# LN1 and head-pair projections in another order in an eight-core transformer layer

**Trace summary.** The page is one execution under the profiler, slowest core; times in us unless marked ns, Lnnn a source line. Parts: engine busy times, 40 slices in busy tenths (PEclk is TensorE's granted clock), DMA queues, the critical chain, the costliest instruction groups (busy, mean ns, idle before and its releaser), DMA issues.

```text
span 2928.3 us, 54621 instructions; the slowest of 8 cores (2917.3 to 2928.3 us)
## 1 busy us (share of the span) xinstructions
PE 2466.1 (84%) x19764; PEld 1221.7 (42%) x19764; DVE 1397.9 (48%) x2755; ACT 1663.5 (57%) x1845; POOL 258.7 (9%) x247
## 2 busy tenths in 40 slices
PE   1788789999999777677767767999989888999998
PEld 1445445455555444344322223444444333444443
DVE  4445313333333232341276665666566665555552
ACT  3333699999999999899643332222222332444441
POOL 0000000000000000000000001333233332000000
PEclk9998899999999999999976668999999999999999
DMA  5222100000000232750133322444343334345431
GB/s 141 61 67 58 30 2 13 13 12 13 13 13 2 88 109 73 174 159 9 56 109 107 104 79 94 135 135 138 114 173 119 122 113 155 130 139 163 158 130 65
DMA packets 130070, 262.59 MB, mean 90 GB/s; under 512 B 41361, under 2 KB 74129, under 8 KB 129682
## 3 DMA queue, kind: packets, MB, share of 16 engines
q1 hardware_dynamic: 127362, 244.43, 25.5%
q0 software_dynamic: 2448, 14.68, 3.0%
HBM read 198.26 MB, written 75.50 MB: 93 GB/s over the span
## 4 chain that ended last, share of the span: by engine, by line
PE 62%; ACT 17%; DVE 10%; issue 8%; DMA 2%; ACTq 0%; DVEq 0%; SPq 0%; POOLq 0%
PE p L735 15%; ACT ptil L1299 13%; PE pwx L699 12%; PE acc L545 7%; PE pw L624 6%; PE sc L523 6%; PE pcx L714 4%; PE pg L470 4%; PE pf L470 4%; ACT hsb L1390 2%; PE pf L474 1%; DMA xra<-x 1%; DVE bnbuf L1013 1%; DVE bnbuf L1014 1%; ACT xn L1347 1%
## 5 line engine op out<-in xcount | busy, mean ns | idle before, releaser
L1299 ACT ACTIVATE ptil<-sc,negM 128x1024 bf16<-128x1024 f32 x1024 | 1056.6, 1133 | 37.6 <-PE sc L525 32.5
L699 PE MATMUL pwx<-xn,w1c 128*128 128x512 bf16 x2048 | 465.5, 380 | 40.4 <-DVE hsc L1126 39.7
L523 PE MATMUL sc<-qres,kres 64*128 64x512 bf16 x1024 | 393.9, 385 | 122.0 <-ACT ptil L1299 119.9
L545 PE MATMUL acc<-vres,ptil 128*128 128x65 bf16 x8192 | 434.2, 196 | 45.5 <-DVE atok L903 44.6
L735 PE MATMUL p<-w2q,xn 128*128 128x512 bf16 x2048 | 445.2, 380 | 0.0
L545 PEld LDWEIGHTS acc<-vres,ptil 128*128 128x128 bf16 x8192 | 311.2, 98 | 285.1 <-issue 285.0
L525 PE MATMUL sc<-qres,kres 64*128 64x512 bf16 x1024 | 401.6, 392 | 0.0
L1390 ACT ACTIVATE hsb<-pcx,convb_s 128x512 bf16<-128x512 f32 x256 | 161.4, 685 | 380.2 <-PE pcx L714 380.2
L385 POOL TENSOR_SCALAR diag<-ident,convw_s 128x128 bf16<-128x128 bf16 x192 | 236.3, 1246 | 1047.1 <-ACTq L208 602.4
L699 PEld LDWEIGHTS pwx<-xn,w1c 128*128 128x128 bf16 x2048 | 196.5, 98 | 294.6 <-issue 71.5
L735 PEld LDWEIGHTS p<-w2q,xn 128*128 128x128 bf16 x2048 | 200.7, 98 | 240.9 <-issue 2.2
(11 more groups left out here) (163 smaller groups left out, 2228.9 us busy)
## 6 DMA issues: line engine op xcount, KB each, us to landing
wst<-w1t SPq DMA_DIRECT2D x64, 512.0 KB, 4.7
wst<-w2t SPq DMA_DIRECT2D x64, 512.0 KB, 4.3
hs_sp<-hsb SPq DMA_DIRECT2D x64, 512.0 KB, 2.9
xn<-hs_sp SPq DMA_DIRECT2D x32, 1024.0 KB, 11.4
xra<-x SPq DMA_DIRECT2D x32, 512.0 KB, 3.5
xrb<-x SPq DMA_DIRECT2D x32, 512.0 KB, 4.2
x_sp<-x2t SPq DMA_DIRECT2D x32, 512.0 KB, 2.9
w1c<-w1qt_sp SPq DMA_DIRECT2D x64, 256.0 KB, 4.4
```

The costliest lines, as they stand in the source:

```text
L523: te.matmul(sc[:, 0:512], k.kres[0:64, kb:kb + 128], k.qres[0:64, qb:qb + 512], start=True, stop=True, tile_position=(0, 0))
L545: mm = te.matmul(k.acc[:, h * 512 + t * 65:h * 512 + (t + 1) * 65], P[:, h * 512 + t * 128:h * 512 + (t + 1) * 128], V[:, h * 65:(h + 1) * ...
L699: mm = te.matmul(k.pwx[n % 3][:], k.w1c[m % 4][:, kc * 128:(kc + 1) * 128], k.xn[s][:, kc * T + j * 512:kc * T + (j + 1) * 512], start=(kc ...
L1299: a.activation(k.ptil[G % 3][:], k.sc[G % 2][:], AF.Exp, bias=k.negM[:, pi:pi + 1], scale=1.0).then_inc(q["ex"], 1)
```

**Starting point.**

| what | value |
|---|---|
| median of 3 runs | 2936.73 us (2933.25 to 3034.71) |
| the profiled execution's own time | 2929.88 us |
| its span on the slowest core | 2928.3 us (cores 2917.3 to 2928.3) |
| granted TensorE clock, mean by core | 0.944 to 0.948 of full speed |
| TensorE matmuls busy | 2466.1 us, 84% |
| ScalarE busy | 1663.5 us, 57% |
| VectorE busy | 1397.9 us, 48% |
| GpSimd busy | 258.7 us, 9% |

**Computes.**

```python
# x: (16, 2048, 1024) f32, 16 heads of 64; per sequence
x = x + layernorm(attn(layernorm(x)))
x = x + layernorm(ffn(layernorm(x)))

def attn(h):
    q = h @ wq + bq; k = h @ wk; v = h @ wv + bv      # heads of 64
    q, k = rope(q, k)                                 # last 1024 of 2048 positions, in bf16
    out = softmax(q @ k.T / 8) @ v
    return out @ wo + bo

def ffn(h):                                           # hidden size 4096
    h = bit_linear(h, w1)                             # 8-bit rows, ternary weights
    h = silu(depthwise_conv1d(h, conv_w, conv_b))     # 3 taps over positions
    return bit_linear(h, w2)
```

**Change tried.** The first two pairs are projected within LN1 of sequence 0: after tiles 7, 11 and 15 TensorE does the six groups of the next 512 tokens for both, and the last six after LN1. `place` gives each group its number in the new order, and one semaphore (`g_ev`) counts all evictions, where `kq_ev` and `v_ev` did. Pairs 2 to 7 take sequence 1's LN1, three tiles in each pair, with the copies out of `ptr` three tiles behind the statistics (`lag`) where it was two; in LN1 of sequence 0 the lag stays two. The norm of a pair is done in the pair two later and its shift after group 9 there, with two buffers for the squares; the last two norms follow the last pair.

```diff
--- before.py
+++ after.py
@@ -26,6 +26,12 @@
 EPS = 1e-5
 RM = 1536.0
 ENGINES = 5
+
+
+def place(oc, gi):
+
+    kind, j = divmod(gi, 4)
+    return j * 6 + oc * 3 + kind if oc < 2 else oc * 12 + gi
 
...
@@ -110,7 +116,7 @@
     k.rot2 = sb(proj, "rot2", [128, 512], BF16)
     k.rt1 = sb(proj, "rt1", [128, 512], BF16)
     k.rt2 = sb(proj, "rt2", [128, 512], BF16)
-    k.sqb = sb(proj, "sqb", [128, 512], BF16)
+    k.sqb = [sb(proj, f"sqb{i}", [128, 512], BF16) for i in range(2)]
 
     st = ExitStack()
...
@@ -392,9 +398,12 @@
 
 
 def load_qkv(eng, k, u):
-    if u >= 2:
-        eng.wait_ge(k.sem["v_ev"] if u < OC + 2 else k.sem["f_ev"],
-                    4 * (u - 1) if u < OC + 2 else 12 * (u - 1 - OC))
+    if u >= OC + 2:
+        eng.wait_ge(k.sem["f_ev"], 12 * (u - 1 - OC))
+    elif u == 2:
+        eng.wait_ge(k.sem["g_ev"], place(0, 11) + 1)
+    elif u > 2:
+        eng.wait_ge(k.sem["g_ev"], place(u - 2, 11) + 1)
     eng.dma_start(k.wsb[u % 2][:], k.wqkv[u % OC]).then_inc(k.sem["wsb_ld"][u % 2], 16)
 
@@ -416,22 +425,30 @@
     te.wait_ge(k.sem["const"], 1)
     for t in range(NT128):
         tensor_ln1(te, k, t)
-    for oc in range(OC):
+        if t % 4 == 3 and t > 3:
+            for oc in range(2):
+                for kind in range(3):
+                    tensor_group(te, k, oc, kind * 4 + t // 4 - 1)
+    for oc in range(2):
+        for kind in range(3):
+            tensor_group(te, k, oc, kind * 4 + 3)
+    for oc in range(2, OC):
         for gi in range(12):
             tensor_group(te, k, oc, gi)
-            if gi in (2, 8) and oc > 0:
-                tensor_ln1(te, k, NT128 + 2 * oc - 2 + gi // 8)
-            if gi == 4 and oc > 0:
-                if oc > 1:
-                    te.wait_ge(k.sem["m_ok"], oc - 1)
-                tensor_norm(te, k, oc - 1, k.pn)
-        if oc > 0:
-            tensor_shift(te, k, oc - 1, k.pn)
-    te.wait_ge(k.sem["m_ok"], OC - 1)
-    tensor_norm(te, k, OC - 1, k.pn)
-    tensor_ln1(te, k, 2 * NT128 - 2)
+            slot = 3 * (oc - 2) + gi // 4
+            if gi % 4 == 2 and slot >= 3:
+                tensor_ln1(te, k, NT128 + slot - 3)
+            if gi == 4:
+                if oc > 2:
+                    te.wait_ge(k.sem["m_ok"], oc - 2)
+                tensor_norm(te, k, oc - 2, k.pn)
+            if gi == 9:
+                tensor_shift(te, k, oc - 2, k.pn)
     tensor_ln1(te, k, 2 * NT128 - 1)
-    tensor_shift(te, k, OC - 1, k.pn)
+    for u in (OC - 2, OC - 1):
+        te.wait_ge(k.sem["m_ok"], u)
+        tensor_norm(te, k, u, k.pn)
+        tensor_shift(te, k, u, k.pn)
     phase_end(te, k)
     phase_begin(te, k, 1)
@@ -480,16 +497,14 @@
 
 def tensor_group(te, k, oc, gi):
     q = k.sem
-    n = oc * 12 + gi
-    if n == 0:
-        te.wait_ge(q["ln1_ev0"], NT128)
-        te.wait_ge(q["ln1_ev1"], NT128)
+    n, j = place(oc, gi), gi % 4
+    if oc == 0 and gi < 4:
+        te.wait_ge(q["ln1_ev0"], 4 * j + 4)
+        te.wait_ge(q["ln1_ev1"], 4 * j + 4)
     if gi == 0:
         te.wait_ge(q["wsb_ld"][oc % 2], 16 * (oc // 2 + 1))
-    if gi < 4 and oc > 0:
-        te.wait_ge(q["v_ev"], 4 * oc - 3 + gi)
-    elif gi >= 4:
-        te.wait_ge(q["kq_ev"], 8 * oc + gi - 3)
+    if n >= 4:
+        te.wait_ge(q["g_ev"], n - 3)
     X3 = k.xn[0][:].rearrange("p (c n) -> p c n", n=T)
     for sub in range(4):
...
@@ -750,27 +765,29 @@
     o = Order(k.sem["vorder"])
     vector_const(v, k, o)
     for t in range(NT128 + 2):
-        vector_ln1(v, k, o, t, 0, NT128)
+        vector_ln1(v, k, o, t, 0, NT128, 2)
         if t == 5:
             vector_const2(v, k, o)
     for oc in range(OC):
         for j in range(2, 4):
-            v.wait_ge(k.sem["kq_ev"], 8 * oc + j + 1)
+            v.wait_ge(k.sem["g_ev"], place(oc, j) + 1)
             vector_rope(v, k, o, k.kres, oc, j)
-        if oc > 0:
-            vector_norm(v, k, oc - 1, k.pn)
-        vector_ln1(v, k, o, NT128 + 2 * oc, NT128, 2 * NT128)
+        if oc >= 2:
+            vector_ln1(v, k, o, NT128 + 3 * (oc - 2), NT128, 2 * NT128, 3)
         for j in range(2, 4):
-            v.wait_ge(k.sem["kq_ev"], 8 * oc + j + 5)
+            v.wait_ge(k.sem["g_ev"], place(oc, 4 + j) + 1)
             vector_rope(v, k, o, k.qres, oc, j)
+        if oc >= 2:
+            vector_ln1(v, k, o, NT128 + 3 * (oc - 2) + 1, NT128, 2 * NT128, 3)
+            vector_norm(v, k, oc - 2, k.pn)
+            vector_ln1(v, k, o, NT128 + 3 * (oc - 2) + 2, NT128, 2 * NT128, 3)
+            vector_shift(v, k, oc - 2, k.pn)
         vector_squares(v, k, oc)
-        vector_ln1(v, k, o, NT128 + 2 * oc + 1, NT128, 2 * NT128)
-        if oc > 0:
-            vector_shift(v, k, oc - 1, k.pn)
-    vector_norm(v, k, OC - 1, k.pn)
-    for t in (2 * NT128, 2 * NT128 + 1):
-        vector_ln1(v, k, o, t, NT128, 2 * NT128)
-    vector_shift(v, k, OC - 1, k.pn)
+    for t in (2 * NT128 + 2,):
+        vector_ln1(v, k, o, t, NT128, 2 * NT128, 3)
+    for u in (OC - 2, OC - 1):
+        vector_norm(v, k, u, k.pn)
+        vector_shift(v, k, u, k.pn)
     phase_end(v, k)
     phase_begin(v, k, 1)
...
@@ -828,9 +845,9 @@
         o.inc(v.reciprocal(k.stat[:, so + 2:so + 3], k.stat[:, so + 2:so + 3]))
         v.wait_ge(o.h, o.n)
         ln_shift(v, k, so, q["ln1_mb"])
-    if lo <= t - 2 < hi:
-        i, x = (t - 2) % NT128, k.xn[(t - 2) // NT128]
-        v.wait_ge(q["ln1_tp"], 2 * (t - 2) + 1)
+    if lo <= t - lag < hi:
+        i, x = (t - lag) % NT128, k.xn[(t - lag) // NT128]
+        v.wait_ge(q["ln1_tp"], 2 * (t - lag) + 1)
         v.tensor_copy(x[:].rearrange("p (c n) -> p c n", n=T)[:, 0:4, i * 128:(i + 1) * 128],
                       k.ptr[0][:].rearrange("p (c n) -> p c n", n=128)).then_inc(q["ln1_ev0"], 1)
@@ -853,10 +870,10 @@
 def vector_squares(v, k, u):
     q = k.sem
     oc = u % OC
-    if u > 0:
-        v.wait_ge(q["nb_mm"], u)
+    if u >= 2:
+        v.wait_ge(q["nb_mm"], u - 1)
     for base, buf in ((0, k.qres[:, oc * T:(oc + 1) * T]), (256, k.kres[:, oc * T:(oc + 1) * T])):
-        ins = v.tensor_tensor(k.sqb[:, base:base + 256], buf[:, 0:2048:8], buf[:, 0:2048:8],
+        ins = v.tensor_tensor(k.sqb[u % 2][:, base:base + 256], buf[:, 0:2048:8], buf[:, 0:2048:8],
                               op=OP.mult)
     ins.then_inc(q["rope"], 1)
@@ -1264,29 +1281,28 @@
     q = k.sem
     a.wait_ge(q["const"], 1)
     for t in range(NT128 + 2):
-        scalar_ln1(a, k, t, 0, NT128)
-    a.wait_ge(q["const"], 2)
-    for oc in range(OC):
+        scalar_ln1(a, k, t, 0, NT128, 2)
+        if t == 5:
+            a.wait_ge(q["const"], 2)
+        if t >= 9 and t % 4 == 1:
+            for oc in range(2):
+                for kind in range(3):
+                    scalar_group(a, k, oc, kind * 4 + t // 4 - 2)
+    for oc in range(2):
+        for kind in range(3):
+            scalar_group(a, k, oc, kind * 4 + 3)
+    for oc in range(2, OC):
         for gi in range(12):
-            kind, j = divmod(gi, 4)
-            cols = slice(oc * T + j * 512, oc * T + (j + 1) * 512)
-            n = oc * 12 + gi
-            a.wait_ge(q["g_mm"], n + 1)
-            if kind == 0:
-                a.activation(k.kres[:, cols], k.pg[n % 4][:], AF.Identity, scale=1.0, bias=0.0
-                             ).then_inc(q["kq_ev"], 1)
-            elif kind == 1:
-                a.activation(k.qres[:, cols], k.pg[n % 4][:], AF.Identity, scale=0.125,
-                             bias=k.bq_pre[:, oc:oc + 1]).then_inc(q["kq_ev"], 1)
-            else:
-                V = k.vres[:, (oc * NKT + j * 4) * 130:(oc * NKT + j * 4 + 4) * 130].rearrange(
-                    "p (t g c) -> p t g c", g=2, c=65)
-                a.copy(V[:, :, :, 0:64], k.pg[n % 4][:].rearrange("p (t g c) -> p t g c", g=2, c=64)
-                       ).then_inc(q["v_ev"], 1)
-            if gi in (3, 7):
-                scalar_ln1(a, k, NT128 + 2 * oc + gi // 4, NT128, 2 * NT128)
-    for t in (2 * NT128, 2 * NT128 + 1):
-        scalar_ln1(a, k, t, NT128, 2 * NT128)
+            scalar_group(a, k, oc, gi)
+            slot = 3 * (oc - 2)
+            if gi == 2 and oc > 2:
+                scalar_ln1(a, k, NT128 + slot - 1, NT128, 2 * NT128, 3)
+            if gi == 6:
+                scalar_ln1(a, k, NT128 + slot, NT128, 2 * NT128, 3)
+            if gi == 10:
+                scalar_ln1(a, k, NT128 + slot + 1, NT128, 2 * NT128, 3)
+    for t in (2 * NT128 + 1, 2 * NT128 + 2):
+        scalar_ln1(a, k, t, NT128, 2 * NT128, 3)
     phase_end(a, k)
     phase_begin(a, k, 1)
@@ -1310,7 +1326,26 @@
     phase_end(a, k)
 
 
-def scalar_ln1(a, k, t, lo, hi):
+def scalar_group(a, k, oc, gi):
+    q = k.sem
+    kind, j = divmod(gi, 4)
+    n = place(oc, gi)
+    cols = slice(oc * T + j * 512, oc * T + (j + 1) * 512)
+    a.wait_ge(q["g_mm"], n + 1)
+    if kind == 0:
+        a.activation(k.kres[:, cols], k.pg[n % 4][:], AF.Identity, scale=1.0, bias=0.0
+                     ).then_inc(q["g_ev"], 1)
+    elif kind == 1:
```

(24 more changed lines are left out.)

**Effect.** Change in run time: +0.61%.

| | before | changed |
|---|---|---|
| median | 2983.5 us (5 runs, from 2933.25) | 2952.88 us (5 runs, from 2950.57) |
| ratio to before, 95% interval | | 1.0061 [1.0037, 1.0085] |
| span of a core in the profiled execution, mean of 8 | 2924.3 us | 2946.6 us |
| first score matmul (end of the first phase), mean of 8 cores | 339.3 us | 362.0 us |
| the same on the core with the longest span | 337.7 us (core 2) | 364.8 us (core 0) |

Three of the five executions of the kernel before, and one of the changed kernel's, were slow ones, with a lower granted clock on some cores; they lift the median before (2936.73 us in the first three), and the ratio leaves them out, so the two medians aren't to be divided. The changed kernel is 0.6% slower, about 18 us. The first phase is 22.7 us longer and the span of a core 22.3 us, so all of the loss arises in the phase that the change touches.

What follows compares the result with a forecast made beforehand. No engine is full in the first stage; waits set it. 125 + 3 + 33 + 35 + 4 x 37.5 = 346 us against 331, the end 3 more: +18 us. Predicted 2952 us, range 2922 to 2975.

Steps and rivals of the forecast that it cites:

- the sum of the six pairs behind the first two: Pairs 2 to 7 of the first stage: 33 us for the third pair, 35 for the next, then four at 37.5.
- the ropes owed for the first two pairs: Third pair: held to 33 us by ropes still owed for pairs 0 and 1, 5.7 us per two ropes.
- The end of the phase, two norms in a row: End of the first stage: two norms now follow one another, costing 3 us more.
- The transposes' wait: Three LN1 tiles in a pair: transposes wait for ScalarE's eviction of the tile before, about 3 us each, three times a pair.
- pair of 37 us: Each of the five later pairs: 22 + 1.5 + 9 + 4.5, about 37 us, the first of the five 35.
- The shift's wait: In the five later pairs, the shift after group 9 waits for ropes, an LN1 tile and the norm: about 4.5 us.
- The bursts in LN1: 24 groups (42 us) moved into or right behind LN1; little of it hides; the last of them at 125 us.
- 3 us for the third pair's weights: After the 24 groups: 3 us of waiting for the third pair's weights, which are now requested late.
- the wait of 4.3 us at the start of a pair: Start of each pair: the 4.3 us wait for ScalarE's evictions is removed, as statistics no longer sit behind the pair's ropes.
- The strongest way to the other side: Bursts hide in LN1's DMA waits, slot waits are short: six pairs at 29 us end near 290 us, kernel 2900 us.

**Why the prediction was right on the time, and where a step of it failed.**

The forecast was 2952 us, 18 us more in the first phase; measured were 2952.88 us, a ratio of 1.0061, and a phase longer by 22.7 us on the mean of the cores, 27 us between the two cores with the longest spans.

**The main cause of the loss.** In pairs 3 to 7 TensorE has waits that it didn't have: at the transposes of three LN1 tiles a pair, 2.2 to 2.4 us each, and 4.6 us at the shift. A pair takes 37.5 us where it took 30.8. It was shown by taking the waits away: with the transposes one group later, nothing else changed, the phase ended 31.5 us earlier and the kernel took 2925.04 us, ratio 0.9955 to before. With the shift two groups later and the weights' load issued ahead of the root as well, a pair took 25.7 us and the kernel 2886.3 us, ratio 0.9865.

**The step that failed: the sum of the six pairs behind the first two.** They were put at 33 + 35 + 4 x 37.5 = 218 us and took 225.4 us on the mean of the cores, 226.8 us on core 0 (128.7 to 355.6). What the sum had at nothing is the load of the next pair's weights behind the root. On core 0 the third pair took 36.6 us: its end is held by the ropes owed for the first two pairs, as the prediction said, with 7.7 us at the shift, and then by 3.1 us for the fourth pair's weights, requested at 155.9 us behind the root, which it did not have. The other part on this core is mostly one pair of 41.5 us, in which the granted clock was 0.79 where its neighbours had 0.90 and 0.92; core 1 has one of 40.0 us, and in the kernel before the pairs of core 1 vary less, from 30.8 to 32.4 us. Why one pair and not the next has the low clock stays open.

**What was luck.** The end of the phase, two norms in a row, was to cost 3 us more; from the last group to the first score matmul it took 9.3 us, and 9.1 before. So the forecast's 18 us in the phase were short by 4.7 us though 3 of them never came. That the whole time came within 1 us owes something to the execution too: the profiled ones, in which the phase was read, took 2955.48 us and 2929.88 us, 25.6 us apart, while the ratio gives 18.

**The transposes' wait: right in kind, a little large.** It was argued that a lag of three tiles puts ScalarE's copy of the tile before into the same slot, behind the group's eviction, the root and the normalisation, about 3 us each. Measured were 2.40, 0.77 + 1.56 and 2.19 us, about 6.9 us a pair instead of 9. Part of the difference is that TensorE does half of the transposes before it waits for ScalarE's copy, which the estimate left out. What is missing here was made good by a term that the prediction left out: the group behind the shift's wait ran at 1.2 GHz and took 3.54 us where the next took 1.79. So its pair of 37 us is near the measured 37.5 partly because 2.1 us too many stand against 1.8 us left out.

**The shift's wait: right in size, not in what it hangs on.** 4.5 us were forecast and 4.63 measured. The prediction had the third pair's weights requested late, but not that GpSimd's list ties every later pair's weights to a root: the load of pair u+1 stands behind the root of pair u-2, which now falls in pair u and not in pair u-1. So the shift moved alone gained 1.4 us, and the next pairs waited 33.7 us for weights; with the load issued ahead of the root the phase ended another 40.4 us earlier. The Trainium skill, DMA: Bandwidth & Descriptors, section Anatomy of one DMA, says that DMA engines don't wait on semaphores, and that the issuing sequencer waits before it dispatches. The trace agrees: in the changed kernel the load is issued at 230.22 us, right behind the root that starts at 229.70 us, though its buffer was free from 202.5 us, when the last group of the pair before had been emptied.

**The bursts in LN1: right.** The last of the 24 groups of the first two pairs was put at 125 us and ended at 125.0; 3 us for the third pair's weights, measured 3.7. With these groups all behind LN1 the third pair started 5 us later, so of the 12 groups that lie inside LN1, 23.9 us of matmuls, about 5 us are hidden. Each burst holds up ScalarE's list, and with it the next tiles: the square root of the next tile starts at 73.63 us, behind the burst's last eviction at 73.15, and LN1's end moved from 85 to 102 us.

**Where the gain went.** There is one: the third pair starts 20 us earlier (127.3 us against 147.0). With the 24 groups all behind LN1 it started at 132.5 us, so 5 us come from the bursts and nearly 15 from the new order of the groups, which has no waits for evictions and no tiles of sequence 1 between them: in that kernel the 24 groups took 42 us, where the first two pairs took 60. And the wait of 4.3 us at the start of a pair is gone, as forecast. The six pairs behind give back all of it and 23 us more. The strongest way to the other side, six pairs at 29 us and 2900 us in all, did not come, but it was near in the code: the same order with two matmul slots and one load moved gives 25.7 us a pair and 2886 us.

**What to carry to other kernels.**

When a pipeline's lag grows by one, look in every engine's list at where the instruction that frees the buffer now stands beside the one that needs it: in the same slot it puts that engine's whole slot into the other's path. Here one group more between the two took 31.5 us off a phase of 362. When a late step moves back, look at what else stands behind it in its engine's list, above all loads: here a 0.6 us root held back a transfer of 7 to 10 us. And before taking a wait for the bottleneck, ask what would be waited for next: removing the shift's wait alone gained 1.4 us, the load's order with it 41.8.

**What the runs showed of the hardware.**

Nothing but one point of size. The load of a pair's weights (768 KB written, read as twice that in f32) took a median of 7.6 us from issue to landing in the kernel before and 7.2 us in the changed one, over the six such loads from 110 to 330 us on all 8 cores; single ones took 6.7 to 9.9 us. By the Trainium skill, DMA: Bandwidth & Descriptors, section Anatomy of one DMA (2.0 us and the bytes at 436 GB/s), 1.5 MB read would be an estimated 5.6 us. The measured times decide; what makes the difference was not tried.
